# One source tile in 32 looked up by TensorE instead of fetched by GpSimd

**Profile.** How to read it: one execution, slowest core, us unless ns; L and a number is a source line. 1 busy time by engine, 2 the same in 40 slices (tenths; PEclk the granted TensorE clock), 3 DMA queues, 4 the chain that set the end, 5 groups by cost and what they waited for, 6 DMA issues and landing times.

```text
span 1231.3 us, 11298 instructions
## 1 busy us (share of the span) xinstructions
PE 656.5 (53%) x2540; PEld 486.0 (39%) x2540; DVE 743.7 (60%) x1860; ACT 427.8 (35%) x1137; POOL 769.9 (63%) x821
## 2 busy tenths in 40 slices
PE   0720343365435543564346532664375759999990
PEld 0610332244224432443234322443254736767670
DVE  6702385558665766568556865586577874444435
ACT  3640243144323442244314431344142542222220
POOL 5677777777777777777777777777730024444430
PEclk9965676776677767777677767767687569999995
DMA  8563443444444444444344444444384211212217
GB/s 279 199 120 107 109 110 107 109 110 109 107 110 112 108 108 109 110 110 109 107 110 110 110 107 108 111 109 107 105 293 157 72 48 61 66 64 67 63 44 258
DMA packets 78788, 142.20 MB, mean 115 GB/s; under 512 B 22113, under 2 KB 50243, under 8 KB 78595
## 3 DMA queue, kind: packets, MB, share of 16 engines
q0 software_dynamic: 38992, 108.47, 31.7%
q1 hardware_dynamic: 37147, 30.44, 8.2%
q10 hardware_dynamic: 2584, 2.56, 0.6%
HBM read 125.57 MB, written 16.48 MB: 115 GB/s over the span
## 4 chain that ended last, share of the span: by engine, by line
POOL 50%; PE 20%; issue 18%; DVE 7%; DMA 3%; PEldq 1%; PEld 1%; SPq 0%; DVEq 0%; ACT 0%; POOLq 0%; ACTq 0%
POOL ring L531 49%; PE psum L730 7%; PE psum L752 6%; PE psum L742 2%; PE psum L590 2%; DMA ring<-in_x 2%; PE psum L682 1%; PEldq L642 1%; PEld psum L640 1%; PE psum L719 1%; PE psum L673 1%; DVE acc L1479 1%; DVE acc L1480 1%; DVE ring L1042 1%; DVE acc L1132 1%
## 5 line engine op out<-in xcount | busy, mean ns | idle before, releaser
L531 POOL DMA_INDIRECT ring<-h_tab,srcP x664 | 631.0, 950 | 202.3 <-issue 202.3
L640 PE MATMUL psum<-ring,shared 128*128 128x260 f32 x1328 | 389.0, 450 | 446.5 <-DVE acc L1132 388.9
L640 PEld LDWEIGHTS psum<-ring,shared 128*128 128x128 f32 x1328 | 285.5, 223 | 536.7 <-DVE acc L1132 404.4
L846 ACT ACTIVATE shared<-iota_f,Dcol 128x128 f32<-128x128 f32 x664 | 202.0, 386 | 31.0 <-PEq L642 30.9
L1219 DVE TENSOR_TENSOR ring<-ring,psum 128x2048 f32<-128x2048 f32 x83 | 189.8, 2287 | 2.8
L864 ACT ACTIVATE Ex<-Z 128x128 f32<-128x128 f32 x21 | 6.5, 309 | 515.9 <-DVE Z L1186 515.9
L1132 DVE TENSOR_TENSOR acc<-acc,psum 128x260 f32 x332 | 140.1, 422 | 60.5 <-PEq L642 23.6
L1154 DVE STREAM_TRANSPOSE TB<-ring 128x128 f32<-128x128 f32 x21 | 8.4, 402 | 223.1 <-DMA ring<-h_tab,srcP 223.1
L541 POOL DMA_INDIRECT ring<-z_tab,ring x47 | 45.4, 966 | 109.2 <-DVE ring L1422 95.2
L547 POOL DMA_INDIRECT ys_tab<-shared,ring x47 | 45.8, 975 | 94.2 <-DVE shared L1450 94.2
L948 ACT ACTIVATE RS_all<-psum,tail_consts 128x128 f32<-128x128 f32 x188 | 53.6, 368 | 144.6 <-PE psum L742 144.6
(11 more groups left out here) (291 smaller groups left out, 662.5 us busy)
## 6 DMA issues: line engine op xcount, KB each, us to landing
ring<-h_tab,srcP POOLq DMA_INDIRECT x664, 2.8
ring<-in_L_ffn_W SPq DMA_DIRECT2D x16, 512.0 KB, 11.2
h_tab<-ring SPq DMA_DIRECT2D x10, 260.0 KB, 2.5
ring<-in_x SPq DMA_DIRECT2D x1, 2432.0 KB
z_tab<-ring SPq DMA_DIRECT2D x2, 1024.0 KB, 4.4
ring<-ys_tab SPq DMA_DIRECT2D x4, 512.0 KB, 8.8
ring<-ys_tab ACTq DMA_DIRECT2D x4, 512.0 KB, 9.6
out<-acc SPq DMA_DIRECT2D x4, 512.0 KB
```

Source lines behind the costliest of these rows:

```text
L531: pool.indirect_dma_start(out=ring[:, t % RING, :], out_offset=None, in_=h_tab, in_offset=bass.IndirectOffsetOnAxis(ap=srcP[:, t:t + 1], a ...
L640: pe.matmul(sums[G_at % NSUM][:, 0:MW], dst_oh[:, n % OHB, 2 * g + r, :], ring[:, t % RING, :], start=(r == 0), stop=(r == 1))
L846: last = act.activation(dst_oh[:, n % OHB, k, :], iota_f[:, :], ACT.Square, scale=-1.0, bias=Dcol[:, t:t + 1])
```

**Timings so far.**

| | before |
|---|---|
| median of 3 runs | 1235.94 us |
| the profiled execution's own time, and its span | 1233.1 us, 1231.3 us |
| TensorE matmul busy | 656.5 us (53%) |
| VectorE busy | 743.7 us (60%) |
| ScalarE busy | 427.8 us (35%) |
| GpSimd busy | 769.9 us (63%) |
| mean granted TensorE clock | 0.765 of full speed |

**Computes.**

```python
def gat(x, edge_src, edge_dst, W, a_src, a_dst):          # x is the layer-normed (2500, 256) input
    h = einsum('nf,hfo->nho', x, W)                       # 4 heads of 64
    e_s = einsum('nho,ho->nh', h, a_src)
    e_d = einsum('nho,ho->nh', h, a_dst)
    scores = leaky_relu(e_s[edge_src] + e_d[edge_dst], 0.2)
    m = segment_max(scores, edge_dst, num_segments=2500)
    ex = exp(scores - m[edge_dst])
    denom = segment_sum(ex, edge_dst, 2500)
    alpha = ex / maximum(denom[edge_dst], 1e-9)
    return relu(segment_sum(alpha[:, :, None] * h[edge_src], edge_dst, 2500)).reshape(2500, 256)

def ffn(x, gamma, beta, Wr, br, W1, b1, W2, b2):
    xn = layernorm(x) * gamma + beta
    top_vals, top_idx = top_k(xn @ Wr + br, 2)            # of 8 experts
    return sum of the two chosen experts' W2[e].T gelu(W1[e].T xn + b1[e]) + b2[e],
           weighted by softmax(top_vals)

x = x + gat(layernorm(x), src, dst, ...)
x = x + ffn(x, ...)
```

**Modification.** Of each phase one tile (two of the first) is not fetched by GpSimd; in all 22 of 664. Its rows are computed instead by TensorE from `h_here`, all 20 blocks of `h` kept on chip: VectorE makes a one-hot matrix of each tile's source numbers in two comparisons of 128x1280 (`source_lanes`), TensorE multiplies it with the 20 blocks in 20 accumulating products (`look_up`), and ScalarE copies the sum into the ring (`keep`). The source numbers are stored to `s_tab` and loaded as a row broadcast over the partitions. The ring shrinks from 128 to 96 tiles to make room for `h_here`; the fetches still run at most 80 tiles ahead. Two semaphores of the output loads are merged.

```diff
-    RING = 128
+    RING = 96
+    SPACE = 128
     AHEAD = 80
+    LOOK = [[NPH_ * PH + n for n in at] for NPH_, at in enumerate(
+        [(30, 31), (31,)] + [(31,)] * (NPH - 3) + [(23,)])]
+    LOOKS = [t for tiles in LOOK for t in tiles]
+    FIRST_LOOKS = len(LOOK[0]) + len(LOOK[1])
...
+    def slot(t):
+        return (t + PH) % RING
...
         @block.sync
+                    sp.dma_start(s_tab.rearrange("(g p) e -> p g e", p=P), s_f).then_inc(rs_stored, 16)
...
+            def load_sources(q):
+                if q >= SR:
+                    sp.wait_ge(src_oh_made, 2 * (q - SR + 1))
+                sp.dma_start(src_row[:, q % SR, :], s_tab[LOOKS[q], :].partition_broadcast(P))\
+                  .then_inc(src_in[q % SR], 16)
+
+            for q in range(FIRST_LOOKS):
+                load_sources(q)
             sp.wait_ge(chain_put, 48)
...
             for f in range(2, NPH):
                 load_chain(f)
                 load_X(f)
+                load_sources(FIRST_LOOKS + f - 2)
...
         @block.gpsimd
             for t in range(NT):
                 if t % BT == 0 and t >= AHEAD:
                     pool.wait_ge(batch_done, (t - AHEAD) // BT + 1)
+                if t in LOOKS:
+                    continue
                 pool.indirect_dma_start(
-                    out=ring[:, t % RING, :], out_offset=None, in_=h_tab,
+                    out=ring[:, slot(t), :], out_offset=None, in_=h_tab,
...
         @block.tensor
+            def look_up(q):
+                if q:
+                    pe.wait_ge(looked, q)
+                if q > FIRST_LOOKS:
+                    pe.wait_ge(fac_used, q - FIRST_LOOKS)
+                for u in range(2):
+                    pe.wait_ge(src_oh_made, 2 * q + u + 1)
+                    for b in range(NB // 2):
+                        pe.matmul(found, src_oh[:, u, b, :], h_here[:, u * (NB // 2) + b, :],
+                                  start=(u == 0 and b == 0), stop=(u == 1 and b == NB // 2 - 1))
+                    pe.drain().then_inc(half_used, 1)
+
+            pe.wait_ge(lay_copied, 4)
+            look_up(0)
+            look_up(1)
...
             pe.wait_ge(router_ready, 1)
+            for q in range(2, FIRST_LOOKS):
+                look_up(q)
             for f in range(NPH - 1):
...
                 batch(n + 2)
                 if f < NPH - 2:
+                    look_up(FIRST_LOOKS + f)
                     factor(f + 1)
                 batch(n + 3)
...
         @block.scalar
-                if i >= 2:
-                    act.wait_ge(h_stored[i % 2], 16 * (i // 2))
-                act.activation(h_stage[:, i % 2, :, :], two[:, :, 0:MW], ACT.Copy).then_inc(h_copied, 1)
+                act.activation(h_here[:, 2 * i:2 * i + 2, :], two[:, :, 0:MW], ACT.Copy).then_inc(h_copied, 1)
...
+            def keep(q):
+                act.wait_ge(half_used, 2 * q + 2)
+                act.activation(ring[:, slot(LOOKS[q]), :], found, ACT.Copy).then_inc(looked, 1)
...
+            keep(0)
             one_hots(0)
             one_hots(1)
             lay_seeds(0)
             lay_seeds(1)
+            keep(1)
             exponents(0)
+            for q in range(len(LOOK[0]), FIRST_LOOKS):
+                keep(q)
             for f in range(NPH - 2):
...
                 exponents(f + 1)
+                keep(FIRST_LOOKS + f)
                 one_hots(n + 4)
                 one_hots(n + 5)
...
         @block.vector
+            def source_lanes(q):
+                v.wait_ge(src_in[q % SR], 16 * (q // SR + 1))
+                for u in range(2):
+                    if q:
+                        v.wait_ge(half_used, 2 * (q - 1) + u + 1)
+                    v.tensor_tensor(src_oh[:, u, :, :],
+                                    src_row[:, q % SR, :].unsqueeze(1).broadcast_to([P, NB // 2, P]),
+                                    node_id[:, u * (NB // 2):(u + 1) * (NB // 2)].unsqueeze(2)
+                                    .broadcast_to([P, NB // 2, P]), ALU.is_equal).then_inc(src_oh_made, 1)
...
+            source_lanes(0)
+            source_lanes(1)
...
             gates(0)
+            for q in range(2, FIRST_LOOKS):
+                source_lanes(q)
             weights(0)
...
                 flush(n)
                 if f < NPH - 2:
+                    source_lanes(FIRST_LOOKS + f)
                     weights(f + 1)
```

More of the change, by code:

```diff
@@ L71, in gat_moe_kernel @@
     PB = PH // BT
+    LOOK = [[NPH_ * PH + n for n in at] for NPH_, at in enumerate(
+        [(30, 31), (31,)] + [(31,)] * (NPH - 3) + [(23,)])]
+    LOOKS = [t for tiles in LOOK for t in tiles]
+    FIRST_LOOKS = len(LOOK[0]) + len(LOOK[1])
+    assert LOOKS[-1] == NT - 1
     assert NT % BT == 0 and CHUNKS * P == E and RING % PH == 0 and H * PH == P
@@ L86, in gat_moe_kernel @@
     ds_tab = nc.dram_tensor("ds_tab", (CHUNKS, 2 * P), i32).ap()
+    s_tab = nc.dram_tensor("s_tab", (TABT, P), fp32).ap()
     rs_tab = nc.dram_tensor("rs_tab", (TABT, P), fp32).ap()
@@ L105, in gat_moe_kernel @@
         bank = [psum[:, i, :] for i in range(8)]
-        ring = sb("ring", [P, RING, MW])
-        ring_flat = ring[:, :, :].rearrange("p s w -> p (s w)")
+        space = sb("space", [P, SPACE, MW])
+        ring = space[:, 0:RING, :]
+        ring_flat = space[:, :, :].rearrange("p s w -> p (s w)")
         used = [0]
@@ L120, in gat_moe_kernel @@
         xT0 = early(4 * F).rearrange("p (u b k n) -> p u b k n", u=2, b=2, k=KF)
-        h_stage = early(4 * MW).rearrange("p (u b f) -> p u b f", u=2, b=2)
         wide = HF + 2 * H
@@ L129, in gat_moe_kernel @@
         ends_f = early(1)
-        drow = early(NB * RL, i32).rearrange("p (u j) -> p u j", u=NB)
         brow = early(RL, i32)
@@ L143, in gat_moe_kernel @@
         st0 = early(NB * 6).rearrange("p (b s) -> p b s", s=6)
-        mean, rstd, sm1, sm2, qn, node_id, node_half = (early(NB) for _ in range(7))
+        mean, rstd, sm1, sm2, qn, node_half = (early(NB) for _ in range(6))
         qi = early(NB, i32)
@@ L156, in gat_moe_kernel @@
         cmp_o = early(TG * NB).rearrange("p (g b) -> p g b", g=TG)
-        assert used[0] <= RING * MW, used
+        assert used[0] <= SPACE * MW - NB * RL, used
+        used[0] = SPACE * MW - NB * RL
+        assert used[0] <= RING * MW
+        drow = early(NB * RL, i32).rearrange("p (u j) -> p u j", u=NB)
+        used[0] = RING * MW
+        h_here = early(NB * MW).rearrange("p (b w) -> p b w", b=NB)
+        src_oh = early(NB * P).rearrange("p (u b e) -> p u b e", u=2, b=NB // 2)
+        SR = 4
+        src_row = early(SR * P).rearrange("p (u e) -> p u e", u=SR)
+        assert used[0] <= SPACE * MW, used
         srcP = sb("srcP", [P, NPH * PH], i32)
@@ L181, in gat_moe_kernel @@
         spos = sb("spos", [P, NB], i32)
+        node_id = sb("node_id", [P, NB])[:, :]
         e_node = sb("e_node", [P, NB, 2 * H])
@@ L235, in gat_moe_kernel @@
         n_blk, n_incl, n_excl = late(NE), late(NE), late(NE)
-        assert (NPH - 1) * PH % RING == 0 and used[0] <= PH * MW
+        assert slot((NPH - 1) * PH) == 0 and slot((NPH - 2) * PH) == 2 * PH and used[0] <= PH * MW
         used[0] = PH * MW
@@ L239, in gat_moe_kernel @@
         x_again = x_again_flat.rearrange("p (b f) -> p b f", b=NB)
-        w1_all = late(NE * KF * HID).rearrange("p (e w) -> p e w", e=NE)
-        FREED = (RING - PH) * MW
+        FREED = 2 * PH * MW
         assert used[0] <= FREED
@@ L244, in gat_moe_kernel @@
         w2_all = late(NE * FC * F).rearrange("p (e c f) -> p e c f", e=NE, c=FC)
+        assert FREED <= used[0]
         raw_off = late(NB * NE).rearrange("p (b e) -> p b e", e=NE)
@@ L261, in gat_moe_kernel @@
         node_ix, dest_ix = late(NH, i32), late(NH, i32)
+        assert used[0] <= RING * MW, used
+        used[0] = RING * MW
+        w1_all = late(NE * KF * HID).rearrange("p (e w) -> p e w", e=NE)
         parts = [0]
@@ L316, in gat_moe_kernel @@
         z_ready, ex_ready = sem("z_ready"), sem("ex_ready")
+        src_oh_made, half_used, looked = (
+            sem(n) for n in ("src_oh_made", "half_used", "looked"))
+        src_in = [sem(f"src_in{u}") for u in range(SR)]
         squared, oh_made = sem("squared"), sem("oh_made")
@@ L319, in gat_moe_kernel @@
         soft = bank[6]
+        found = bank[6][:, 2 * H:2 * H + MW]
         sums = [bank[i] for i in range(6)]
@@ L342, in gat_moe_kernel @@
         y_put = [sem(f"y_put{u}") for u in range(YB)]
-        yA_in = [sem(f"yA_in{n}") for n in range(NB // OUT_SET)]
-        yB_in = [sem(f"yB_in{n}") for n in range(NB // OUT_SET)]
+        y_in = [sem(f"y_in{n}") for n in range(NB // OUT_SET)]
         combined = sem("combined")
@@ L384, in _ @@
                 sp.dma_start(h_tab[2 * i * P:(2 * i + 2) * P, :].rearrange("(b p) f -> p b f", p=P),
-                             h_stage[:, i % 2, :, :]).then_inc(h_stored[i % 2], 16)
+                             h_here[:, 2 * i:2 * i + 2, :]).then_inc(h_stored[i % 2], 16)
```

(38 more changed lines are left out.)

**After the run.** The edit cost 3.4% of the run time.

The changed kernel takes 1277.57 us (median of 8 runs, 1274.03 to 1279.37) where the kernel before took 1235.22 us (8 runs): a ratio of 1.0341, 95% interval 1.0328 to 1.0353. It is slower by about 42 us; the profiled execution took 1274.69 us, its span is 1272.9 us.

The account below looks back on a forecast made before the run. GpSimd's row fetches were taken to bound the loop until the last awaited fetch, with added work mostly in slack: 1235.9 - 26.4 + 0.5 = 1210 us, 8 times in 10 between 1203 and 1217 us.

Parts of the forecast that it names:

- The pace of the kernel before, and the size of the saving: Edge loop: GpSimd's fetches set the pace at 1.255 us a tile; 21 of 22 dropped fetches save 26.4 us.
- It starts as that wait starts: TensorE's look-up, 16 or 9 us, starts with VectorE's wait for fetches and fits before the next batch, about 18 us later.
- The 2.9 us of comparisons a phase: VectorE: two comparisons of 1.43 us each, just ahead of a wait of 9 to 11 us, fall into slack.
- The fetches were taken to keep their pace: GpSimd in the edge loop: remaining fetches stay at 1.255 us a tile; the added comparisons cost only VectorE time.
- The way to be slower: TensorE at slow clock needs 42.7 us a phase against 40.2 for fetches: about 1283 us; slower by over 0.2%: 0.04.
- The tail: End of the kernel, after the loop: the same work as before.
- The start: SyncE's additional store and loads at the start delay the first fetch by no more than about 1 us.

**Why the prediction was wrong.**

The forecast was 1210 us; the kernel took 1277.57 us. The main cause is the place of the look-up in TensorE's queue. Moving it ahead of the third batch of each phase, with nothing else changed, brought 1228.28 us, where the kernel before took 1233.24 us on the same chip. That is a ratio of 0.9958 where the changed kernel has 1.0341: some 47 us from the order alone.

**The pace of the kernel before, and the size of the saving: right, as far as GpSimd goes.** A fetch costs GpSimd 1.255 us and its fetches ran without a stop. With the look-up moved and the comparisons cut to a thirty-second of their width, the kernel took 1208.23 us, 25.0 us less than before; the forecast had put 26.4 us on the path and 0.5 us of new cost.

**"It starts as that wait starts": this step failed.** The prediction let TensorE do the look-up while VectorE waits for fetches and does the softmax work. But in the trace TensorE does its work in the order of its program, and the batch ahead of the look-up can't end in that time: its sums need PSUM banks that VectorE empties only after the softmax work. In the trace after, that batch stands still for 11.88 us, the look-up of 9.35 us begins at 633.08 with the softmax work over, and VectorE then waits 9.18 us for the next batch. That is 188.6 us of waiting for batches in the whole run, 23 times (23.6 us before), while the wait for fetches, 223.1 us before, is down to 26.7. The one wait took the place of the other, so a phase grew only from 40.2 to 42.0 us, 18 times; the one from phase 19 to 20, which had no wait for fetches to give up, grew from 41.6 to 49.5 us. With the look-up left in its place but, from the fourth on, cut from 20 products to 2, the kernel took 1228.47 us: at that place it is the length of the products that costs. The 2.9 us of comparisons a phase, taken to vanish in VectorE's wait for fetches, stand in the same chain once that wait is gone; no run tells their share in the changed kernel.

The row that says so was on the page before: TensorE's batches (L640) waited 388.9 us for VectorE's additions (L1132), and the view of waits has it as 38 times:

```profile
L640 PE MATMUL psum<-ring,shared 128*128 128x260 f32 x1328 | 389.0, 450 | 446.5 <-DVE acc L1132 388.9
...
PE psum L640 <- DVE acc L1132: 388.9, 38, 27.5
```

The timeline of one phase before has that wait in the middle of the third batch, across the very stretch in which the look-up was to run (this view ends at 650 us):

```profile
629.41 1.99 PE L640 MATMUL psum<-ring,shared 128*128 128x260 f32 x8 [0.23 <-issue]
649.49 0.80 PE L640 MATMUL psum<-ring,shared 128*128 128x260 f32 x1 [18.09 <-DVE acc L1132]
```

TensorE was idle in that stretch, but it was not free: its queue stood in a half-done batch.

**The fetches were taken to keep their pace; they don't, and this step too failed.** The prediction counted the comparisons as VectorE's time only. While VectorE compares 128x1280 numbers with both operands in SBUF, the fetches beside it take longer, up to 2.25 us in the changed kernel instead of 0.95. With the look-up moved, all fetches took 629.0 us with full comparisons and 609.6 us with narrow ones, and the kernel 1228.28 and 1208.23 us. The Trainium skill, SBUF — State Buffer, "SBUF: two separate sides", says that VectorE and GpSimd share one pair of ports as an exclusive lock, that a VectorE instruction with two SBUF inputs contends for it with a GpSimd instruction that reads SBUF, and that the one that starts second is blocked for the whole of the other. These traces agree on the direction: 19.4 us more in the fetches, near the comparisons alone. The size is less than the comparisons' length: 0.92 us for a pair that lasts 2.9 us, and the comparisons themselves never grew (1482 to 1495 ns). That the ports are the reason is not shown, as no run put an operand elsewhere. The look-up thus gives back 0.92 of the 1.255 us a tile that it saves, and even in the right order it is worth only 5 us: 26.4 - 19.4 us, less the 1.8 us by which the first fetch came later there, is 5.2 us.

**The way to be slower was named, with the wrong mechanism.** It had TensorE at its slow clock and full, 1283 us. The granted clock between phases 1 and 19 rose from 0.73 to 0.85 of full speed with the added products, and TensorE's matmuls were busy 488.7 us of 756.15, not full. That the time came out near that figure is a coincidence: the loss came from TensorE and VectorE taking turns instead of working side by side.

**The fetches saved were hardly worth anything in the changed kernel.** With all 664 fetches put back and the look-ups kept, it took 1281.41 us, a ratio of 1.0385 to the kernel before, against 1.0341 without the 22. So at most about 5 us of their 27.6 us came through, and between phases 1 and 19 no more than 1.0 us (757.2 against 756.2 us). Once VectorE and TensorE set the phase at 42.0 us, GpSimd had time to spare, and its limit of 80 tiles ahead held it back for 25.2 us.

**The tail: right. The start: near, but its saving was gone at once.** The added store and loads were to cost the first fetch no more than about 1 us. In the profiles it started at 73.08 us in the changed kernel and between 74.87 and 76.09 in its variants, against 74.25 before, so from 1.2 us earlier to 1.8 us later. By phase 1 three fetches were saved, 3.8 us, yet the changed kernel was only 0.5 us ahead: the fetches beside the first comparisons had grown. From phase 20 to the end it took 1.0 us longer. The ring of 96 tiles cost nothing that shows: with the look-up moved, GpSimd waited only for its own issue, 197.0 us in all, in that same ring.

**What to carry to other kernels.**

Idle time of an engine is room for new work only if the engine's queue is free to reach that work: before you put something into a gap, find the instruction that stands at the head of the queue in the gap, and what it waits for. If it waits half-done for the very engine whose time you hope to hide behind, put the new work ahead of it. And if the point is to relieve GpSimd's fetches, look at how long the fetches take beside each long VectorE instruction that you add, here one with two SBUF operands, and count that too.

**What the runs showed of the hardware.**

Each pair of 128x1280 float32 comparisons, 2.9 us of VectorE with both operands in SBUF, lengthened the indirect DMA issues beside it: from 0.95 us to as much as 2.25 us in the changed kernel, and by 0.92 us a pair on average with the look-up moved. The elementwise products of 128x2048 with one operand in PSUM, 2287 ns each, stand all through the loop of the kernel before, and so do additions of 128x256 with both operands in SBUF that take 0.41 us; there a fetch stayed between 942 and 1133 ns. Whether the place of the operands or the form of the instruction makes the difference, no run here separates. With more products in the loop, TensorE's granted clock went from 0.73 to 0.85 of full speed between phases 1 and 19, and a batch's product from (389.0 / 664) 0.59 us to (358.7 / 664) 0.54 us.
